# A block of two attentions and two gated low-rank layers: fewer GpSimd operations, sums without DRAM in the last group, and new instruction orders

### Which function is being tuned?

```python
x = x + attn_a(layernorm(x)); x = x + ffn(layernorm(x))
x = x + attn_b(layernorm(x)); x = x + ffn(layernorm(x))   # x is (8, 256, 512), float32

def attn(x, w):       # 32 query heads, 8 key/value heads, head size 16; attn_b is the same with its own weights
    q, k, v = split(x @ w_qkv); q, k = rope(q), rope(k)    # each key/value head serves 4 query heads
    s = einsum('bhsd,bhtd->bhst', q, repeat(k)) / 4; s = where(causal, s, -inf)
    return einsum('bhst,bhtd->bhsd', softmax(s), repeat(v)) @ w_o

def ffn(x):           # 8 experts of rank 16, the best 2 chosen by the gate
    weights, selected = top_k(x @ gate_w.T, 2); w = softmax(weights)
    w_full = sum(one_hot(selected, 8) * w[..., None])
    return x @ base_w.T + base_b + 2 * einsum('ebsr,eor,bse->bso', low(x, lora_A), lora_B, w_full)
```

### What was edited?

- The keys are no longer multiplied by the mask in an operation of their own (`rm` is gone). ScalarE multiplies by the mask's two columns as it rounds (`rh`, two activations of 128x256), and the low part (`rl` of block 2) is formed by two combined operations of 128x256, which from slot 1 on stand in VectorE's list, before in GpSimd's.
- The gate's four comparisons with product on GpSimd become one comparison on VectorE (`gr`) and one product on GpSimd (`gt`).
- `power` treats two tiles in one operation, except for the first two and the last two tiles.
- The last group (h = 31) doesn't send its sums through DRAM: ScalarE copies them to `ND` beside the output, one DMA for each parity brings them to the rows that need them (`xq`), and reciprocal, product, rounding and low part are done by halves of 128 queries (`rq`, `mq`, `hq`, `lq`).
- All engines' lists have a new order, and TensorE's results go to other PSUM banks `T`. Below, only the loop of GpSimd's list and the lists' ends are shown.

```diff
@@ -16,6 +16,7 @@
 SLOTS = NL * NB
+LAST = 2 * SLOTS - 1
...
-                w.wait_ge(S["rm"], s)
+                w.wait_ge(S["rl2"], s)
...
-
-        def rope_rm(e, w, s):
-            w.wait_ge(S["c_km"], 16)
-            w.wait_ge(S["ra2"], s + 1)
-            for gg in range(4):
-                w.wait_ge(S[f"st{gg}"], 48 * s)
-            e.tensor_tensor(Kl.bitcast(F32), R[:, 8, :].bitcast(F32).unsqueeze(1).to_broadcast([P, 2, 256]),
-                            kmask[:, :].unsqueeze(2).to_broadcast([P, 2, 256]), ALU.mult).then_inc(S["rm"], 1)
 
         def rope_rl(e, w, s, b):
             w.wait_ge(S[f"rh{b}"], s + 1)
@@ -218,8 +211,10 @@
                 r = roped(b)
                 e.tensor_tensor(r, r.bitcast(F32), Rh[:, chunks(b), :].bitcast(F32), ALU.subtract).then_inc(S[f"rl{b}"], 1)
             else:
-                e.tensor_tensor(Kl, Kl.bitcast(F32), Kh.bitcast(F32),
-                                ALU.subtract).then_inc(S["rl2"], 1)
+                for a in range(2):
+                    ins = e.scalar_tensor_tensor(Kl[:, a, :], R[:, 8, :].bitcast(F32), kmask[:, a:a + 1],
+                                                 Kh[:, a, :].bitcast(F32), ALU.mult, ALU.subtract)
+                ins.then_inc(S["rl2"], 1)
 
 
...
+
+            def xq(h):
+                w.wait_ge(S["oe0"], h + 1)
+                w.wait_ge(S["oe1"], h + 1)
+                e.dma_start(ND[1:P:2, 0, :, :, :], EF[0:P:2, 1, :, :, :]).then_inc(S["xc"], 16)
+                e.dma_start(ND[0:P:2, 1, :, :, :], EF[1:P:2, 0, :, :, :]).then_inc(S["lc"], 16)
 
...
-                w.wait_ge(S["ol"], 2 * (n // 2) + 1 + k // 2)
+                w.wait_ge(S["ol"], 2 * (n // 2) + 1 + k // 2 + int(n == 2 * NT - 1 and k > 1))
...
             def rh(s, b):
-                w.wait_ge(S[f"ra{b}" if b < 2 else "rm"], s + 1)
+                w.wait_ge(S[f"ra{b}"], s + 1)
                 for gg in range(4):
                     w.wait_ge(S[f"st{gg}"], 48 * s)
                 if b < 2:
                     copy(Rh[:, 2 * b:2 * b + 2, :], R[:, 2 * b:2 * b + 2, :].bitcast(F32)).then_inc(S[f"rh{b}"], 1)
                 else:
-                    copy(Kh, Kl.bitcast(F32)).then_inc(S["rh2"], 1)
+                    w.wait_ge(S["c_km"], 16)
+                    for a in range(2):
+                        ins = e.activation(Kh[:, a, :], R[:, 8, :].bitcast(F32), ACT.Identity, scale=kmask[:, a:a + 1])
+                    ins.then_inc(S["rh2"], 1)
...
                 src = t[:, :].rearrange("p (j o t) -> p o j t", j=2, o=2)
                 copy(EF[:, :, q, :, :], src)
-                copy(ND[:, 0, q, :, :], src[:, 0, :, :]).then_inc(S[f"oe{q}"], 1)
+                if h == LAST:
+                    copy(ND[:, :, q, :, :], src).then_inc(S[f"oe{q}"], 1)
+                else:
+                    copy(ND[:, 0, q, :, :], src[:, 0, :, :]).then_inc(S[f"oe{q}"], 1)
 
             def oh(h):
                 s, G = divmod(h, 2)
@@ -779,6 +789,12 @@
                 w.wait_ge(S["om"], 2 * s)
                 copy(OH[:, 2 * G:2 * G + 2, :, :].rearrange("p j q t -> p q j t"),
                      ND[:, 0, :, :, :]).then_inc(S["oh"], 1)
+
+            def hq(h, q):
+                s, G = divmod(h, 2)
+                w.wait_ge(S["mu"], h + 1 + q)
+                w.wait_ge(S["om"], 2 * s)
+                copy(OH[:, 2 * G:2 * G + 2, q, :], ND[:, 0, q, :, :]).then_inc(S["oh"], 1)
...
+
+            def rq(h, q):
+                w.wait_ge(S["xc"], 16 * (h + 1))
+                w.wait_ge(S["lc"], 16 * (h + 1))
+                e.reciprocal(ND[:, 1, q, :, :], ND[:, 1, q, :, :]).then_inc(S["rp"], 1)
+
+            def mq(h, q):
+                w.wait_ge(S["rp"], h + 1 + q)
+                e.tensor_tensor(ND[:, 0, q, :, :], ND[:, 0, q, :, :], ND[:, 1, q, :, :], ALU.mult).then_inc(S["mu"], 1)
+
+            def lq(h, q):
+                G = h % 2
+                w.wait_ge(S["oh"], h + 1 + q)
+                w.wait_ge(S["ol"], h + q)
+                e.tensor_tensor(OL[:, 2 * G:2 * G + 2, q, :], ND[:, 0, q, :, :],
+                                OH[:, 2 * G:2 * G + 2, q, :].bitcast(F32), ALU.subtract).then_inc(S["ol"], 1)
...
             def gr(s):
                 w.wait_ge(S["gn"], s + 1)
                 e.reciprocal(wsel[:, :, 0], gn[:, :]).then_inc(S["w0"], 1)
+                w.wait_ge(S["c_iota"], 16)
+                w.wait_ge(S["mif"], s + 1)
+                w.wait_ge(S["wf"], s)
+                e.tensor_tensor(tw.rearrange("p i k x -> p (i k) x"), iota[:, :].unsqueeze(1).to_broadcast([P, 4, 8]),
+                                mif.rearrange("p i k -> p (i k)").unsqueeze(2).to_broadcast([P, 4, 8]),
+                                ALU.is_equal).then_inc(S["te"], 1)
...
-            def power(c, n):
+
+            def power(c, n, m=1):
                 f, i = int(c == "f"), n % 2
-                w.wait_ge(S["ne" + c], n + 1)
-                w.wait_ge(S[c + "xn"], n - 1)
-                e.tensor_tensor(rs[:, f, i:i + 1], ve_[:, f, i:i + 1], half[:, 0:1], ALU.pow).then_inc(S["np" + c], 1)
+                w.wait_ge(S["ne" + c], n + m)
+                w.wait_ge(S[c + "xn"], n + m - 2)
+                e.tensor_tensor(rs[:, f, i:i + m], ve_[:, f, i:i + m], half[:, 0:m], ALU.pow).then_inc(S["np" + c], m)
...
             def gt(s):
-                w.wait_ge(S["c_iota"], 16)
+                w.wait_ge(S["te"], s + 1)
                 w.wait_ge(S["w1"], s + 1)
-                w.wait_ge(S["mif"], s + 1)
-                w.wait_ge(S["wf"], s)
-                for i in range(2):
-                    for k in range(2):
-                        ins = e.tensor_scalar(tw[:, i, k, :], iota[:, :], mif[:, i, k:k + 1], wsel[:, i, k:k + 1],
-                                              ALU.is_equal, ALU.mult)
-                ins.then_inc(S["tw"], 1)
+                t4 = tw.rearrange("p i k x -> p (i k) x")
+                e.tensor_tensor(t4, t4, wsel.rearrange("p i k -> p (i k)").unsqueeze(2).to_broadcast([P, 4, 8]),
+                                ALU.mult).then_inc(S["tw"], 1)
...
             for s in range(4, 12):
-                causal(8 * s - 3, 0)
-                addbias(2 * s - 3); causal(8 * s - 3, 2); causal(8 * s - 2, 0); causal(8 * s - 2, 2)
+                addbias(2 * s - 4); addbias(2 * s - 3); causal(8 * s - 3, 2); causal(8 * s - 2, 0)
-                causal(8 * s - 1, 0); causal(8 * s - 1, 2); mu(2 * s - 2); rs_(s + 1, 2); ol(2 * s - 2)
-                gt(s - 2); fH(s - 2); rc(s + 1, 2); rc(s + 1, 0); causal(8 * s, 0); ra(s + 1, 2); rs_(s + 1, 0)
-                causal(8 * s, 2); rm(s + 1); causal(8 * s + 1, 0); ra(s + 1, 0)
+                causal(8 * s - 2, 2); causal(8 * s - 1, 0); causal(8 * s - 1, 2); mu(2 * s - 2); rs_(s + 1, 2)
+                ol(2 * s - 2); rc(s + 1, 0); rc(s + 1, 2); ra(s + 1, 2); rs_(s + 1, 0); gt(s - 2)
+                power("a", 2 * s + 4, 2); fH(s - 2); ra(s + 1, 0); causal(8 * s, 0); causal(8 * s, 2)
-                causal(8 * s + 1, 2)
-                rc(s + 1, 1); causal(8 * s + 2, 0); power("a", 2 * s + 4); causal(8 * s + 2, 2); rl(s + 1, 2)
-                power("a", 2 * s + 5)
+                causal(8 * s + 1, 0); causal(8 * s + 1, 2); rc(s + 1, 1)
-                mu(2 * s - 1); rs_(s + 1, 1)
+                rs_(s + 1, 1); mu(2 * s - 1)
-                ol(2 * s - 1); rl(s + 1, 0); ra(s + 1, 1); causal(8 * s + 3, 0); causal(8 * s + 3, 2)
-                rl(s + 1, 1); power("f", 2 * s - 2); addbias(2 * s - 2); causal(8 * s + 4, 0)
-                causal(8 * s + 4, 2); power("f", 2 * s - 1)
...
+            st(63, 1); st(63, 2); xc(29); rd(29); store(26); rr(29); store(27); xc(30); rd(30); rr(30); xq(31)
+            store(28); store(29); store(30); store(31)
...
+            oh(30); gate_exp(14); gw(14); oe(31, 1, T[0]); oe(31, 0, T[1]); lora_high(14, T[0]); hq(31, 0)
+            hq(31, 1); norm("f", 30); norm("f", 31); high("f", 30, T[2]); high("f", 31, T[3]); fe(30, T[1])
+            fe(31, T[2]); gate_exp(15); gw(15); lora_high(15, T[1])
...
+                Am(4 * s + 2, 3); rl(s + 1, 2); lora_low(s - 2, T[2]); Am(4 * s + 2, 4); Am(4 * s + 2, 5)
...
+            fE(28, T[0]); fE(29, T[3]); fG(14); gr(14); lora_low(14, T[0]); rq(31, 0); fx(28, T[2])
+            fx(29, T[3]); rq(31, 1); mq(31, 0); mq(31, 1); lq(31, 0); lq(31, 1); ox(30, T[1]); stats("f", 30)
+            ox(31, T[0]); stats("f", 31); low("f", 30, T[2]); low("f", 31, T[3]); fE(30, T[1]); fE(31, T[2])
...
```

More of the change, by code:

```diff
@@ L325, in _ @@
             sw(0, 2); sw(0, 0); sw(0, 1); st(0, 1); st(1, 1); st(2, 1); st(3, 1); st(0, 0); st(1, 0); st(0, 2)
[L326 to L334, removed]
+            st(1, 2); st(2, 0); st(2, 2); st(3, 0); st(3, 2); sw(1, 2); sw(1, 0); sw(1, 1); st(4, 1); st(4, 0)
+            st(5, 1); st(5, 0); st(4, 2); st(5, 2); xc(0); st(6, 0); st(6, 2); st(6, 1); rd(0); sw(2, 2)
+            sw(2, 0); rr(0); st(7, 0); st(7, 1); st(7, 2); sw(2, 1); xc(1); rd(1); rr(1); st(8, 1); st(9, 1)
```

(88 more changed lines are left out.)

671 lines of the change are left out of this document (295 added, 376 removed).

### Where does the old version spend its time?

One profiled execution on the slowest core, in us unless ns is written; L12 is line 12 of the kernel. 1 busy time (PEld: TensorE's weight loads), 2 busy tenths in 40 slices (PEclk: granted clock), 3 DMA queues, 4 the chain that ended last, 5 costly groups with the idle time before them and its releaser, 6 DMA issues.

```text
span 789.2 us, 15139 instructions
## 1 busy us (share of the span) xinstructions
PE 733.2 (93%) x4340; PEld 561.5 (71%) x4340; DVE 558.2 (71%) x2707; ACT 493.3 (63%) x1086; POOL 589.0 (75%) x733
## 2 busy tenths in 40 slices
PE   6779989999999999799999998989999999999876
PEld 5746768787787777577777777867777787867554
DVE  4676758777686868568686876857687877768423
ACT  5626666676676676567667765766766767664722
POOL 3375787969596886969789895967969696963622
PEclk9877999999999999999999999999999999989999
DMA  9443534452625354362545536254353626251101
GB/s 314 144 115 74 126 87 121 132 118 96 147 88 135 99 160 129 95 152 88 127 124 160 129 84 155 84 118 117 111 126 106 149 83 139 65 138 52 64 27 54
DMA packets 53723, 91.41 MB, mean 116 GB/s; under 512 B 8964, under 2 KB 22020, under 8 KB 53640
## 3 DMA queue, kind: packets, MB, share of 16 engines
q1 hardware_dynamic: 51336, 89.39, 42.6%
q10 hardware_dynamic: 2304, 1.05, 0.5%
HBM read 24.34 MB, written 10.49 MB: 44 GB/s over the span
## 4 chain that ended last, share of the span: by engine, by line
POOL 33%; PE 30%; issue 13%; ACT 8%; DMA 8%; DVE 5%; ACTq 2%; SPq 1%; POOLq 0%; DVEq 0%
POOL PT L1115 6%; DMA Lc<-EF 5%; PE SB L444 5%; POOL R L194 4%; POOL R L205 4%; POOL Qs L199 4%; PE T L460 4%; PE SA L423 3%; POOL ND L230 3%; ACT PT L764 2%; POOL tw L1147 2%; PE T L402 2%; POOL R L221 2%; PE T L403 2%; PE T L404 2%
## 5 line engine op out<-in xcount | busy, mean ns | idle before, releaser
L966 DVE CUSTOM_DVE_ANT_0 SA<-SA,mask 128x128 f32<-128x128 f32 (+1 forms) x1024 | 333.7, 387 | 61.5 <-PE SA L423 37.0
L764 ACT ACTIVATE PT<-SB 128x512 f32<-128x512 f32 x384 | 219.0, 597 | 91.8 <-PE SB L444 62.0
L1115 POOL TENSOR_SCALAR_AFFINE_SELECT PT<-PT 128x512 f32<-128x512 f32 x256 | 160.5, 638 | 84.5 <-ACT PT L764 83.7
L444 PE MATMUL SB<-QK 100*128 100x512 f32 x384 | 153.3, 428 | 6.6 <-ACT PT L764 6.4
L966 DVE DVE_READ_ACCUMULATOR2_ANT nm<- 128x1 f32 x1024 | 143.2, 140 | 0.0
L423 PE MATMUL SA<-QK 96*128 96x512 f32 x256 | 107.9, 441 | 16.4 <-DVE nm L966 16.2
L402 PE MATMUL T<-XH,WQh 128*128 128x256 f32 x384 | 112.8, 294 | 7.8 <-DVE XL L932 7.7
L403 PE MATMUL T<-XL,WQh 128*128 128x256 f32 x384 | 110.3, 287 | 0.0
L404 PE MATMUL T<-XH,WQl 128*128 128x256 f32 x384 | 110.1, 287 | 0.0
L444 PEld LDWEIGHTS SB<-QK 100*128 100x128 f32 x384 | 72.0, 194 | 26.6 <-ACT PT L764 13.2
L460 PE MATMUL T<-PT,V 128*32 128x512 f32 x768 | 89.6, 600 | 0.7 <-POOL PT L1115 0.3
(11 more groups left out here) (104 smaller groups left out, 1624.7 us busy)
## 6 DMA issues: line engine op xcount, KB each, us to landing
QK<-Rh SPq DMA_DIRECT2D x64, 256.0 KB, 4.0
QK<-R SPq DMA_DIRECT2D x64, 192.0 KB, 3.2
Qs<-Qf SPq DMA_DIRECT2D x64, 128.0 KB, 2.0
QK<-R SPq DMA_DIRECT2D x64, 128.0 KB, 2.9
ND<-sums SPq DMA_DIRECT2D x64, 128.0 KB, 2.6
ND<-EF SPq DMA_DIRECT2D x32, 128.0 KB, 2.1
mid<-X SPq DMA_DIRECT2D x16, 256.0 KB, 2.0
X<-mid SPq DMA_DIRECT2D x8, 512.0 KB, 5.1
```

The costliest lines, as they stand in the source:

```text
L444: e.matmul(SB[k % 2][:, :].rearrange("p (j q) -> p j q", j=4), keys(p, 100)[:, u % 2, i // 2, :], queries(p, 100)[:, :, min(i, 1), :], sta ...
L764: e.activation(PT[:, k % RING, :], SB[k % 2][:, :], ACT.Exp, scale=0.25).then_inc(S["ex"], 1)
L966: ins = e.tensor_tensor_reduce(x, x, mask[:, 256 - n:256], 1.0, LOWEST, ALU.add, ALU.max, nm[:, p % 2, 0, 8 * a + 2 * h + q:8 * a + 2 * h ...
L1115: e.affine_select(out=blk, in_=blk, compare_op=ALU.is_ge, fill=0.0, base=0, pattern=[[0, 4], [1, 128]], channel_multiplier=-1).then_inc(S[ ...
```

### What were the times without the change?

| what | value |
|---|---|
| time, median of 3 runs | 795.25 us (791.34 to 796.05) |
| the profiled execution, its time | 791.22 us |
| the profiled execution, its span | 789.2 us |
| TensorE busy | 733.2 us (93%) |
| VectorE busy | 558.2 us (71%) |
| ScalarE busy | 493.3 us (63%) |
| GpSimd busy | 589.0 us (75%) |
| chain that ended last | GpSimd 33%, TensorE 30%, issue 13%, ScalarE 8%, DMA 8%, VectorE 5% |

### Did it help?

New time over old: 0.9718, so faster.

| | before | after |
|---|---|---|
| time, median | 795.65 us (4 runs, 791.34 to 799.14) | 772.9 us (4 runs, 772.15 to 774.24) |
| ratio, 95% interval | | 0.9718 (0.9668 to 0.9769) |
| span of the profiled execution | 789.2 us | 770.6 us |

What follows compares the result with a forecast made beforehand. The prediction took GpSimd and TensorE to pace the rounds together. From 795 us it took 23 us for GpSimd's relief and 2 us at the end, giving 770 us, 8 times in 10 between 752 and 793.

Steps and rivals of the forecast that it cites:

- GpSimd paces the rounds with TensorE: In the rounds of about 46 us, GpSimd (33% of the chain) and TensorE (30%) both set the pace.
- About a third of GpSimd's saving survives, 23 us: Some 71 of 589 us leave GpSimd, 4.5 us a round; with TensorE nearly full, 23 us of it shorten the kernel.
- VectorE gets about 12 us: VectorE takes on about 12 us (30 half products) and has room, busy 35.83 of 45 us.
- The new order is counted in as neutral: TensorE's new order and its banks were counted inside the 23 us gain, with no term of their own.
- 1 to 2 us at the end: At the kernel's end, a DMA begun near 754.4 us replaces the reciprocal and two DMAs: 1 to 2 us gained.
- The first 60 us may give or cost a few: At the kernel's start, with 17 us of TensorE idle, the change may gain or lose a few us.
- The way to the other side: Rounds: TensorE truly full, new orders' waits cost 1 us a round, 805 us; slower by over 1% given 0.10.

### Why was the prediction right?

The main cause of the 22.7 us: GpSimd's work stood in the chain of the rounds (33% of the whole chain), and the change takes 58.5 us of it away, until TensorE alone sets the round. With the old operations of GpSimd put back into the changed kernel, in its new orders, it took 798.83 us, a ratio of 1.0047 to the kernel before, so that the operations are worth 26 us there ((1.0047 - 0.9718) x 795.4). The largest single piece is the gate: that one edit alone, in the old orders, took 782.8 us, 12.6 us less.

The orders have their share, inside the loop. The loop became 21.7 us shorter (370.1 to 348.4 us in the profiled executions), and with the new orders and the old operations it already took 359.0 us, 11.1 less. What the orders take out of a round shows in one wait: VectorE waited 16.7 us in all for the DMA that brings the sums, still 15.1 with the gate's new form in the old orders, and 0.8 with the old operations in the new orders. But with the old operations those orders cost 12.3 us in front of the loop and 8.0 behind it. So the operations give about half of the loop's gain, and let the orders keep theirs.

- *GpSimd paces the rounds with TensorE.* Held. The gate's form alone took 21.7 us from GpSimd and GpSimd's share of the chain from 33% to 9%. TensorE's near-full busy share in the kernel before was no proof that it was the limit: it was marked busy for 177.41 of 184.80 us of four rounds, and nearly the same work, 1,084 against 1,090 matmul records, then fitted into 171.90, at a granted clock of 1.00 against 0.98. The trace agrees with the Trainium skill, Perfetto Trace Analysis, section Identifying the Most-Contended Engine, which holds the matmuls' busy share for a bad measure of how near TensorE is to its peak, because matmuls are pipelined, and asks for the weight loads' share beside the achieved rate: the loads' share was 71% before and is 74% now.
- *About a third of GpSimd's saving survives, 23 us.* The total was met (22.7 us), but by a rate and a size that were both off, and in part by luck. The saving in the profile was 58.5 us, not 71, and more of it came through. The powers gave 12.4 us, not 18, because a pair takes 714 ns and one took 564; the gate gave 20.9, not 18, and the masking its 35.0. That is 68.3 us; GpSimd's total fell by less, as its instructions overlap in the profile and others became longer (the causal selections from 160.5 to 163.6 us). Nor is there one rate: in the old orders 21.7 us taken from GpSimd gave 12.6, and 47.2 us (gate and masking, the keys' low part late in VectorE's list) gave 6.3. In the new orders masking is worth 8.2 us (781.02 us with it undone) and the gate 12.2 (783.43 us with it undone); what is left of the 26, about 6 us, falls to the powers if the pieces add up, for they were not run alone.
- *VectorE gets about 12 us.* This term of the sum was too small: VectorE got 29.9. The half products, 32 of them, took 23.5 us at a mean of 773 ns, and the comparison, left out of the sum, another 8.3. In the changed kernel it did little harm, as VectorE has 4% of its chain.
- *The new order is counted in as neutral.* Over the whole kernel it nearly is: with the old operations it costs 0.5% (0.1 to 0.8%). As a mechanism it isn't neutral, as said above: it saves in the loop and costs outside it, and that the two nearly cancel was not foreseen. The operations need it, too. In the old orders the masking on VectorE and the gate together took 836.21 us where the low part stood early in VectorE's list, 790.46 us where it stood a few calls later, and still 782.8 us without the masking. With the low part early and the powers in pairs at the old places as well it was 892.61 us, GpSimd waiting 97.4 us for the second tile.
- *1 to 2 us at the end.* Against the same kernel with the sums through DRAM the size held: the first half of the output's low part is ready 1.8 us earlier, with reciprocals of 1.75 us (1.9 had been said). Against the kernel before, nothing is gained: counted from the last exponential the low part is ready after 17.0 us there and after 17.2 us now. The new order alone made that path 19.0 us long, which the prediction left out, and the shortcut takes this back. From the last exponential to the end of VectorE's last operation it is 39.3 us before and 39.2 now.
- *The first 60 us may give or cost a few.* They did neither: the first exponential of the kernel starts at 58.8 us before and after. The 3.5 us by which slot 4 starts later arise behind that.
- *The way to the other side* (TensorE full, and VectorE's maxima waiting behind the low part, the pairs for their second tile; 805 us) was a true mechanism in another kernel: it did not happen in the changed one, but it did, harder than said, in the new operations with the old orders (836 and 893 us).

The gain ends where TensorE's limit begins. Leaving the bias addition out, another 40 us of GpSimd, gave 772.73 us and rounds of 171.80 us for four, against 171.90.

What stays open: how the 10 us between the gate alone (782.8 us) and the whole change divide among masking, pairs, order and shortcut. It is open, too, whether GpSimd's mere load paced the kernel before, or the waits of single calls in its list: work that nothing waits for was not taken out of the kernel before, only out of the changed one, and every operation put back had to be given a place.

### What carries over to other kernels?

An engine with 75% busy share can stand in the way of a kernel whose TensorE is marked busy for 93%; the share of the chain points to it. What an operation is worth doesn't go by its size: the gate's four operations of 402 ns on 128x8 values gave 12.6 us for 21.7 us taken, the masking 8.2 us for 35. An operation moved to another engine's fixed list, or fused with a later one, costs by where it stands: the wait for its latest input is handed to everything behind it, and here that cost up to 97 us, four times the whole gain. A new order is judged by stretches and not by the total: here it saved 11 us in the loop and lost 20 outside it. When the chain had gone over to one engine (85% TensorE), relief elsewhere was worth nothing, and one run that leaves such work out showed it.

### What did the runs show of the hardware that was not expected?

The comparison on VectorE, 128x32 with both inputs in SBUF, takes 189 to 1,253 ns in the same kernel. Its line in the changed kernel (durations ns min/median/max), and two of its instances with what GpSimd ran beside them, from the timeline (start us, us, engine, line, operation):

```profile
L1053 DVE TENSOR_TENSOR tw<-iota,mif x16: 189/354/1253, 134.4 to 762.3; 128x32 f32<-128x32 f32 x16
```
```profile
395.92 1.29 POOL L233 TENSOR_TENSOR OL<-ND,OH 128x512 fp32r<-128x512 f32 x1 [0.75 <-ACT OH L702]
397.74 0.19 DVE L1053 TENSOR_TENSOR tw<-iota,mif 128x32 f32<-128x32 f32 x1
...
439.64 1.28 POOL L233 TENSOR_TENSOR OL<-ND,OH 128x512 fp32r<-128x512 f32 x1
440.63 0.34 DVE L1053 TENSOR_TENSOR tw<-iota,mif 128x32 f32<-128x32 f32 x1
```

At 397.74 GpSimd has finished (395.92 + 1.29 = 397.21) and the comparison takes 0.19 us. At 440.63 GpSimd is inside an operation that ends at 440.92, and the comparison ends at 440.97. A third instance starts at 483.50 under a GpSimd product of 1.28 us that began at 483.43, and takes 1.25 us, until just after that one is over. Ten of the 16 comparisons started inside a two-input operation of GpSimd. Nine of them ended 44 to 48 ns after it, whatever was left of it; the tenth started 66 ns before its end and took 189 ns. The half products are held up alike, 466 ns at the least, 773 in the mean, 1,517 at the most. It goes the other way round as well. Two pairs of half products, with GpSimd's operations beside them:

```profile
362.44 0.86 DVE L215 SCALAR_TENSOR_TENSOR R<-R,kmask 128x256 fp32r<-128x256 f32 x2
362.44 2.03 POOL L206 TENSOR_TENSOR R<-R,Qs 128x512 f32<-128x512 f32 x1
...
576.89 2.13 DVE L215 SCALAR_TENSOR_TENSOR R<-R,kmask 128x256 fp32r<-128x256 f32 x2
577.28 1.46 POOL L212 TENSOR_TENSOR R<-R,Rh 128x512 fp32r<-128x512 f32 x1
```

At 362.44 both start together, the pair takes its 0.86 us, and GpSimd's addition takes 2.03 us, where its mean is 1.32. At 576.89 it is VectorE's pair that takes 2.13 us. This agrees with the Trainium skill, SBUF — State Buffer, section Who interferes with whom: a VectorE instruction with two SBUF inputs contends with a GpSimd instruction that reads SBUF. It is also part of why VectorE's share of the moved work was mis-sized: at the least 466 ns the 32 half products would take 14.9 us, and they took 23.5.
